# Channel norm inside the scan program instead of in programs of its own

## The edit

The norm becomes steps (`mean`, `centre`, `square`, `variance`, `deviation`, `scale`) that the three engines' heads in `mamba` call between their own steps, in both layers. Only block 0 of the norm stands ahead of the head's first projection, the other seven are spread behind it, and all eight stand ahead of the first block of scans in each engine's order. The squares are made by one VectorE multiplication of both halves instead of two ScalarE activations, into three buffers instead of two. The first load is half an image. `layer_norm` goes away, and `Combine` of layer 0 no longer holds a norm; there every second group instead of every third is added by ScalarE, as in layer 1.

```diff
+    NB, W = 2 * BATCH, TOK // (2 * BATCH)
+    def __init__(self, nc, m, L, new, space, eps, arrived, x_in):
+        self.nc, self.m, self.eps, self.arrived, self.x_in = nc, m, eps, arrived, x_in
+        self.sem = {k: new(f"{L}_norm_{k}") for k in ("mean", "cent", "sq", "var", "ln", "rstd", "norm")}
+        W = self.W
+        self.sq = space[:, 0:6 * W].rearrange("p (b i w) -> p b i w", b=3, i=2)
+        self.rs = space[:, 6 * W:9 * W].rearrange("p (b w) -> p b w", b=3)
...
+    def x_there(self, eng, q):
+        eng.wait_ge(self.x_in[q if q < 2 else q // 2 + 1], 16)
+    def mean(self, pe, q):
+        nc, sem, ones = self.nc, self.sem, self.m["ones_c"]
+        wait(pe, sem["cent"], q - 1)
+        self.x_there(pe, q)
+        nc.tensor.matmul(self.mean_ps(q), ones[:], self.x(q)[:, 0], start=True, stop=False)
+        nc.tensor.matmul(self.mean_ps(q), ones[:], self.x(q)[:, 1], start=False, stop=True).then_inc(sem["mean"], 1)
+    def centre(self, dve, q):
+        self.x_there(dve, q)
+        dve.wait_ge(self.sem["mean"], q + 1)
+        self.nc.vector.tensor_tensor(self.block_of(q), self.halves(self.x(q)), self.both(self.mean_ps(q)), ALU.subtract
+                                     ).then_inc(self.sem["cent"], 1)
+    def square(self, dve, q):
+        dve.wait_ge(self.sem["cent"], q + 1)
+        wait(dve, self.sem["var"], q - 2)
+        self.nc.vector.tensor_tensor(self.halves(self.sq[:, q % 3]), self.block_of(q), self.block_of(q), ALU.mult
+                                     ).then_inc(self.sem["sq"], 1)
+    def variance(self, pe, q):
+        nc, sem, ones = self.nc, self.sem, self.m["ones_c"]
+        wait(pe, sem["ln"], q - 1)
+        pe.wait_ge(sem["sq"], q + 1)
+        nc.tensor.matmul(self.var_ps(q), ones[:], self.sq[:, q % 3, 0, :], start=True, stop=False)
+        nc.tensor.matmul(self.var_ps(q), ones[:], self.sq[:, q % 3, 1, :], start=False, stop=True).then_inc(sem["var"], 1)
+    def deviation(self, act, q):
         nc, sem, rs = self.nc, self.sem, self.rs
-        if q < self.NB:
-            act.wait_ge(sem["cent"], q + 1)
-            wait(act, sem["var"], q - 1)
-            for i in range(2):
-                nc.scalar.activation(self.rows(self.sq[:, q % 2, i, :]), self.block_of(q)[:, i], ACT.Square
-                                     ).then_inc(sem["sq"], 1)
-        if 0 < q <= self.NB:
-            b = q - 1
-            act.wait_ge(sem["var"], b + 1)
-            wait(act, sem["norm"], b - 2)
-            nc.scalar.activation(rs[:, b % 3, :], self.var_ps(b), ACT.Ln, bias=self.eps).then_inc(sem["ln"], 1)
-            act.wait_ge(sem["ln"], b + 1)
-            nc.scalar.activation(rs[:, b % 3, :], rs[:, b % 3, :], ACT.Exp, scale=-0.5).then_inc(sem["rstd"], 1)
-def layer_norm(nc, m, L, eps, tok=None, loads=(), x_in=None, settled=()):
-    def ready(eng, q):
-        if x_in and q % 2 == 0:
-            eng.wait_ge(x_in[q // 2], 16)
-    with ExitStack() as ctx:
-        norm = Norm(nc, m, L, ctx, ctx.enter_context(semaphores(nc)), eps, 0, ready, tok)
-        block = ctx.enter_context(nc.Block())
-        @block.sync
-        def _(sp):
-            for dst, src, s in loads:
-                sp.dma_start(dst, src).then_inc(s, 16)
-            for s in settled:
-                sp.wait_ge(s, 16)
-        @block.tensor
-        def _(pe):
-            for q in range(norm.steps):
-                norm.tensor(pe, q)
-        @block.vector
-        def _(dve):
-            norm.vector_heads(dve)
-            for q in range(norm.steps):
-                norm.vector(dve, q)
-        @block.scalar
-        def _(act):
-            nc.scalar.preload_act_table_set(EXP_LN)
-            for q in range(norm.steps):
-                norm.scalar(act, q)
+        act.wait_ge(sem["var"], q + 1)
+        wait(act, sem["norm"], q - 2)
+        nc.scalar.activation(rs[:, q % 3, :], self.var_ps(q), ACT.Ln, bias=self.eps).then_inc(sem["ln"], 1)
+        act.wait_ge(sem["ln"], q + 1)
+        nc.scalar.activation(rs[:, q % 3, :], rs[:, q % 3, :], ACT.Exp, scale=-0.5).then_inc(sem["rstd"], 1)
+    def heads(self, tok):
+        for b in range(BATCH):
+            self.nc.vector.memset(self.m["Xn"][:, b * IMG:b * IMG + 1], 0.0)
+            self.nc.vector.tensor_copy(self.m["Xn"][:, b * IMG + 1:b * IMG + PAD], tok)
+    def scale(self, dve, q):
+        dve.wait_ge(self.sem["rstd"], q + 1)
+        self.nc.vector.tensor_tensor(self.block_of(q), self.block_of(q), self.both(self.rs[:, q % 3, :]), ALU.mult
+                                     ).then_inc(self.sem["norm"], 1)
...
+        norm = Norm(nc, m, L, new, sb("space", [P, 9 * Norm.W])[:], eps, arrived, x_in)
...
+            norm.mean(pe, 0)
+            pe.wait_ge(arrived["pack"], 16)
             nc.tensor.matmul(bank(0, P), par("xdt", 4), par("dtw", 4), start=True, stop=True).then_inc(s_tok, 1)
-            pe.wait_ge(s_fold, 3)
+            norm.mean(pe, 1)
+            norm.variance(pe, 0)
+            norm.mean(pe, 2)
+            pe.wait_ge(s_fold, 1)
             nc.tensor.matmul(bank(1, 1), fold[:, 0, :], par("tok"), start=True, stop=True).then_inc(s_tok, 1)
+            pe.wait_ge(norm.sem["norm"], 1)
             u_in(0, 0, range(5))
             z_in(0, 0)
+            norm.variance(pe, 1)
             pe.wait_ge(s_tok, 4)
             project_dt(0, 0)
             pe.wait_ge(sem["zs"], 1)
             project_bc(0, 0)
-            pe.wait_ge(s_zero, 4)
+            norm.mean(pe, 3)
+            norm.variance(pe, 2)
+            pe.wait_ge(arrived["ident"], 16)
+            add_relu(0)
+            pe.wait_ge(s_fold, 3)
+            add_log(0)
             nc.tensor.matmul(tok_ps, w_dt[:], tok[:, 0:1], start=True, stop=True).then_inc(s_tok, 1)
-            for k in range(Q):
-                nc.tensor.matmul(ps[:, 5, k:k + 1], w_b[:, k, :], tok[:, 0:1], start=True, stop=True)
-            add_relu(0)
-            add_log(0)
             u_in(1, 0, range(5))
+            norm.mean(pe, 4)
+            norm.variance(pe, 3)
+            norm.mean(pe, 5)
             project_dt(1, 1)
             pe.wait_ge(sem["bc_out"], 1)
             project_bc(1, 1)
-            spread_b(0, 0, 0)
+            norm.variance(pe, 4)
+            pe.wait_ge(arrived["gate"], 16)
+            for i in range(2):
+                mm = nc.tensor.matmul(gate_ps, m["ones_c"][:], router[:, i, D:WIDE], start=(i == 0), stop=(i == 1))
+            mm.then_inc(s_gate, 1)
+            for k in range(Q):
+                nc.tensor.matmul(first_b[:, k:k + 1], w_b[:, k, :], tok[:, 0:1], start=True, stop=True)
+            norm.mean(pe, 6)
+            norm.variance(pe, 5)
+            pe.wait_ge(arrived["same"], 16)
             pe.wait_ge(tsem["w"], 1)
-            mm = nc.tensor.matmul(ps[:, 5, Q:2 * Q], same[:, 0:P], tok[:, 12:16], start=True, stop=True)
-            mm.then_inc(s_tok, 1)
+            nc.tensor.matmul(first_w, same[:, 0:P], tok[:, 12:16], start=True, stop=True).then_inc(s_tok, 1)
             add_relu(1)
             add_log(1)
+            norm.mean(pe, 7)
+            norm.variance(pe, 6)
+            norm.variance(pe, 7)
+            pe.wait_ge(norm.sem["cent"], Norm.NB)
+            spread_b(0, 0, 0)
             pe.wait_ge(s_tok, 7)
...
+            nc.scalar.activation(ln_one[:, 0:1], m["ones"][:, 0:1], ACT.Ln).then_inc(s_negA, 1)
+            act.wait_ge(arrived["pack"], 16)
             nc.scalar.activation(negA[:, 1, :], par("A"), ACT.Exp).then_inc(s_negA, 1)
-            act.wait_ge(s_negA, 1)
+            act.wait_ge(s_negA, 2)
             nc.scalar.mul(negA[:, 0, :], negA[:, 1, :], -1.0).then_inc(s_negA, 1)
-            nc.scalar.activation(ln_one[:, 0:1], m["ones"][:, 0:1], ACT.Ln).then_inc(s_negA, 1)
-            act.wait_ge(s_negA, 3)
             nc.scalar.mul(ln_one[:, 1:2], ln_one[:, 0:1], -1.0).then_inc(s_negA, 1)
-            act.wait_ge(s_tok, 2)
+            act.wait_ge(s_tok, 1)
             nc.scalar.copy(w_dt[:], bank(0, P)).then_inc(s_tok, 1)
+            norm.deviation(act, 0)
             nc.scalar.preload_act_table_set(SILU)
+            act.wait_ge(s_tok, 3)
             nc.scalar.activation(tok[:, 0:1], bank(1, 1), ACT.Silu, bias=par("conv_b")).then_inc(s_tok, 1)
             silu_u(0, 0)
             silu_z(0, 0)
@@ -557,21 +536,25 @@
             for step in steps(0)[2:]:
                 step()
             take_bc(0, ())
-            act.wait_ge(s_tok, 5)
-            of_tok = softplus_heads(nc, act, tsem, {k: tok[:, 2 + q:3 + q] for q, k in enumerate("arefgl")},
-                                    tok_ps, par("dt_b"), 0)
+            norm.deviation(act, 1)
             act.wait_ge(s_negA, 4)
             take_dt(0, ())
-            for step in of_tok:
+            act.wait_ge(s_tok, 5)
+            for step in softplus_heads(nc, act, tsem, {k: tok[:, 2 + q:3 + q] for q, k in enumerate("arefgl")},
+                                       tok_ps, par("dt_b"), 0):
                 step()
+            norm.deviation(act, 2)
```

(154 more changed lines are left out.)

12 lines of the change are left out of this document (removed).

## The program it belongs to

```python
def _ln_c(v, eps=1e-06):
    m = jnp.mean(v, axis=1, keepdims=True)
    s = jnp.var(v, axis=1, keepdims=True)
    return (v - m) / jnp.sqrt(s + eps)
...
x = x + _L0_conv_ref(_ln_c(x), ...)      # pixel shuffle, in_proj, conv, silu, scan over 2304 pixels an image, out_proj
t = _to_tokens(x)
t = t + _L0_ffn_ref(_ln_t(t), ...)       # top 2 of 8 experts
x = _from_tokens(t, x)
x = x + _L1_conv_ref(_ln_c(x), ...)
...
```

## Baseline

| what | value |
|---|---|
| median of 3 runs | 1747.29 us (1746.45 to 1750.07) |
| profiled execution | 1744.42 us, span 1742.4 us |
| share of the span, PE / VectorE / ScalarE / GpSimd | 83% / 68% / 55% / 67% |
| first matmul of the first mean; first copy that waits for the weights' pack | 6.01 us; 9.14 us |
| two halves of a mean (four matmul instructions, 128x288) | 1.13 us |
| Ln, Exp, of 128x288 | 0.39 us, 0.44 us |
| scale (VectorE, 128x576) | 0.75 us |
| VectorE and GpSimd busy in 60 to 500 us (440 us) | 425.44 us, 434.26 us |
| dw sent, factors asked for, first block starts (layer 0) | 42.42 us, 44.75 us, 54.70 us |

### Its profile

How to read it: one execution, slowest core, us unless ns; L and a number is a source line. 1 busy time by engine, 2 the same in 40 slices (tenths; PEclk the granted TensorE clock), 3 DMA queues, 4 the chain that set the end, 5 groups by cost and what they waited for, 6 DMA issues and landing times. The chain is left out here.

```text
span 1742.4 us, 27103 instructions
## 1 busy us (share of the span) xinstructions
PE 1444.0 (83%) x8076; PEld 986.2 (57%) x8077; DVE 1190.2 (68%) x1145; ACT 955.5 (55%) x1878; POOL 1167.6 (67%) x750
## 2 busy tenths in 40 slices
PE   7677778778757999999976777777777768999996
PEld 5333333333334999999964333333333344999996
DVE  3799999999967222222233999999999966444443
ACT  5788888888843111111136888888888732101112
POOL 0699999999972344444300999999999942455541
PEclk9999999999989999999988999999999988999998
DMA  2886886787739111111143787787678644111115
GB/s 108 186 177 157 175 177 159 169 176 160 171 95 402 31 37 36 36 36 36 28 149 71 172 175 169 160 175 175 156 175 177 149 180 182 43 49 46 48 44 176
DMA packets 73161, 227.58 MB, mean 131 GB/s; under 512 B 12065, under 2 KB 23201, under 8 KB 63649
## 3 DMA queue, kind: packets, MB, share of 16 engines
q1 hardware_dynamic: 63584, 199.81, 46.9%
q0 software_dynamic: 9536, 27.27, 4.9%
HBM read 188.04 MB, written 38.99 MB: 130 GB/s over the span
## 5 line engine op out<-in xcount | busy, mean ns | idle before, releaser
L642 DVE TENSOR_TENSOR_SCAN L_h<-ps,L_h 128x770 f32<-128x770 f32 x384 | 658.5, 1747 | 25.5 <-ACT ps L526 24.8
L713 POOL TENSOR_TENSOR L_h<-L_h,L_cbq 128x1536 f32<-128x1536 f32 x192 | 607.7, 3177 | 12.0 <-DVE L_h L642 12.0
L526 ACT ACTIVATE ps<-L_dwq,L_negA 128x384 f32<-128x384 f32 x768 | 413.0, 573 | 132.7 <-DVE L_h L642 119.2
L723 POOL TENSOR_TENSOR L_h<-L_dwq,L_cbq 128x1152 f32<-128x1152 f32 x96 | 292.1, 3043 | 32.0 <-DMA L_cbq<-cb_rows 32.0
L386 PE MATMUL ps<-L_h,same 128*32 128x384 f32 x1536 | 184.3, 508 | 73.9 <-POOL L_h L713 73.8
L1382 ACT ACTIVATE L0e_hT<-ps 128x512 f32<-128x512 f32 x86 | 51.4, 597 | 268.0 <-PE ps L1347 268.0
L1400 DVE COPY Xn<-L_w 128x2048 f32 x86 | 107.7, 1254 | 121.0 <-PE ps L1347 109.6
L629 DVE TENSOR_TENSOR L_h<-L_dwq,ps 128x1536 f32<-128x1536 f32 x96 | 166.1, 1731 | 15.0 <-DMA L_dwq<-dw_rows 15.0
L376 PE MATMUL ps<-L_u,wp 128*128 128x384 f32 x288 | 134.3, 549 | 32.1 <-DVE L_h L629 32.0
L1347 PEld LDWEIGHTS ps<-L0e_xT,Xn 128*128 128x128 f32 x1376 | 158.7, 194 | 2.7 <-DVE L0e_xT L1393 1.7
L1347 PE MATMUL ps<-L0e_xT,Xn 128*128 128x128 f32 x1376 | 158.9, 277 | 1.4 <-DVE L0e_xT L1393 1.4
(11 more groups left out here) (278 smaller groups left out, 2125.4 us busy)
## 6 DMA issues: line engine op xcount, KB each, us to landing
L_dwq<-dw_rows SPq DMA_DIRECT2D x192, 384.0 KB, 6.4
L_cbq<-cb_rows SPq DMA_DIRECT2D x192, 288.0 KB, 10.9
dw_rows<-L_dw SPq DMA_DIRECT2D x48, 384.0 KB, 2.3
L_w<-in_up SPq DMA_DIRECT2D x16, 1024.0 KB, 13.3
L_w<-in_down SPq DMA_DIRECT2D x8, 1024.0 KB, 31.0
L_w<-results SPq DMA_DIRECT2D x32, 256.0 KB, 6.2
L_w<-in_down SPq DMA_DIRECT2D x8, 512.0 KB, 26.7
tok_rows<-Xn POOLq DMA_DIRECT2D x4, 768.0 KB, 10.8
```

Of the source, the lines that this page charges most:

```text
L526: nc.scalar.activation(da(c), dwq[:, r, c % Q, 0, :], ACT.Exp, scale=negA[:, 0, c:c + 1]).then_inc(sem["da"], 1)
L642: nc.vector.tensor_tensor_scan(h_pair(r, j), da_pair(j), h_pair(r, j), 0.0, ALU.mult, ALU.add).then_inc(sem["scan"], 1)
L713: nc.gpsimd.tensor_tensor(hc[:, Q * k:Q * k + Q, :], driven(r, k), spread(cbq[:, r, k, :]), ALU.mult).then_inc(sem["hc"], 1)
L723: nc.gpsimd.tensor_tensor(driven(r, k)[:, g:Q], dwq[:, r, g:Q, 1, :], cbq[:, r, Q + 3 - k, :].unsqueeze(1).to_broadcast([P, Q - g, T]), AL ...
```

## On the chip

New time over old: 0.9899, so faster.

The changed kernel took 1729.99 us (median of 4 runs, 1728.74 to 1734.01), the kernel before 1748.35 us (4 runs, 1746.45 to 1750.07). The ratio is 0.9899 with an interval of 0.9879 to 0.9919: 18 us faster, between 14 and 21.

A forecast was written before the change was run, and what follows sets the result against it. Nothing at its peak: norms and heads are chains between three engines, each head ending in a wait for factors. Layer 0 saves 5.7 us, layer 1 5.9 us, GpSimd perhaps one more, together 11.6 to 13 us: 1734.8 us, range 1727 to 1742.

The forecast's parts named there:

- combine or norm ahead of the head goes: Layer 1, first load of results to head: 43.3 us with the norm in the combine, 20.0 us of it go.
- first projection of layer 0 earlier: Layer 0's head: projection needs only pack, fold and norm block 0, so starts at 13.9 us, 16.1 us earlier.
- block 0 of the norm ahead of layer 1's projection: Layer 1's head: it also pays 3.7 us for this block before its projection.
- from the first projection to the factors: Both heads, ahead of dw: one variance, one mean and a wait for the Ln add about 3.4 us.
- from the factors to the first block: Both heads, after dw: 4 means, 5 variances and some 15 VectorE operations, tied by waits, add 7.0 us.
- GpSimd's early start: Head's end: GpSimd's first operation, bound by its transfer and not the norm, may give back one more microsecond.
- The other side: Both heads: in-order queues with a waiting norm step add 12 us of uncounted stalls, time 1749 us; slower given 0.04.

## Review

### Why the prediction was right, and where its sum was off

**The main cause: the norm runs in the wait for the spread factors.** Before, in both layers, the eight blocks of the norm stood in a row ahead of the head, and later the head asked for its factors and VectorE stood idle for 6.5 us until they landed. The change puts seven of the eight blocks behind the first projection, so that the factors are asked for earlier (at 28.58 us instead of 44.75 us in layer 0) and the rest of the norm runs while they travel. The first block of scans starts at 47.88 us instead of 54.70 us, and the way from the first experts' results to layer 1's first block takes 62.0 us instead of 69.2 us. With all eight blocks put ahead of the projection again and every other part of the change kept, the kernel took 1748.0 us against 1747.7 us for the kernel before (ratio 0.9996, 0.9984 to 1.0008): without the overlap nothing of the gain is left. (There the row of the norm ended 2.9 us later than before, since VectorE makes the squares too, but without the hand-over between programs layer 0's projection started only 0.5 us later, at 30.60 us.) With layer 0 alone changed it took 1742.4 us, with layer 1 alone 1741.7 us: the layers hold alike parts. With the squares back on ScalarE it took 1733.4 us against 1729.4 us on the same chip, so at most a small part is theirs. No run tried the third buffer of squares by itself.

**The range and the direction.** I forecast 1734.8 us in a range of 1727 to 1742 and a gain of 12.5 us; 1729.99 us and 18 us were measured, and 1729.43 us in a second measurement. Point by point, from the traces (layer 0, layer 1):

| term of the sum | forecast | measured |
|---|---|---|
| combine or norm ahead of the head goes | none, -20.0 | none, -19.8 |
| first projection of layer 0 earlier | -16.1, none | -14.9, none |
| block 0 of the norm ahead of layer 1's projection | none, +3.7 | none, +3.8 |
| from the first projection to the factors | +3.4, +3.4 | -1.3, -0.4 |
| from the factors to the first block | +7.0, +7.0 | +9.4, +9.1 |
| sum | -5.7, -5.9 | -6.8, -7.2 |

The measured terms are differences of starts: in layer 0 the projection at 30.10 and 15.21 us, the factors at 41.71 and 25.54 us, the block at 54.70 and 47.88 us; in layer 1 the head at 928.97 - 885.65 = 43.3 us and 903.11 - 879.63 = 23.5 us behind the first request, then the projection 2.1 and 5.9 us, the factors 10.7 and 10.3 us, the block 13.1 and 22.3 us behind the step before each. The two sums, 11.6 us forecast and 14.0 us measured, came near partly by luck: in each layer one way was priced 4 to 5 us too long and the next 2 us too short.

**The term of the combine** (the time that goes when the combine no longer holds a norm) was right to 0.2 us. It was read from the same combine without a norm in layer 1, which is the best kind of row: the thing itself, run elsewhere in the same kernel.

**The first projection of layer 0 came 1.3 us later than forecast** (15.21 us against 13.9 us). I had counted one mean and one variance behind the weights' pack. In the order of the program two means and one variance stand there, and their six matmul pairs took 1.16 to 1.33 us each, where the same pairs took 0.65 us from 17.57 us on. The profile's clock row reads 1.00 for this stretch all the same, so the row alone would have misled here.

**The way from the first projection to the factors was mis-sized by 4 to 5 us in each layer.** I had added the norm's matmuls (3.4 us) to the row of before, and the way became shorter. The larger part is that these matmuls cost almost nothing; the smaller is that the row of before ran partly at half the clock. Timeline of the kernel before, TensorE at the start of layer 0's head and at both first projections:

```profile
28.44 0.58 PE L402 MATMUL ps<-gates,ones_c 128*128 128x8 f32 x4 [2.48 <-PEq L64]
...
30.10 3.55 PE L343 MATMUL ps<-Xn,L_fold 128*128 128x192 f32 x10
...
931.06 3.26 PE L343 MATMUL ps<-Xn,L_fold 128*128 128x192 f32 x10
```

Table by stretches, first of the kernel before and then of the changed one (length, busy time and instructions of each engine, granted clock, DMA share, GB/s):

```profile
core 0: us, PE busy (x) PEld busy (x) DVE busy (x) ACT busy (x) POOL busy (x), PEclk, DMA share, GB/s
30.00:33.65 3.65, 3.65 (x13) 3.65 (x13) 0.08 (x4) 2.15 (x6) 0.00 (x0) 0.50 0.00 0
```

```profile
core 0: us, PE busy (x) PEld busy (x) DVE busy (x) ACT busy (x) POOL busy (x), PEclk, DMA share, GB/s
15.20:17.10 1.90, 1.90 (x13) 1.90 (x14) 1.87 (x5) 0.54 (x2) 0.00 (x0) 1.00 0.02 3
```

The granted clock was 0.50 (1.2 GHz) in the kernel before, whose TensorE had stood idle for 2.5 us at the hand-over between the two programs, and its ten matmuls took 3.55 us. In the changed kernel TensorE comes from the norm's matmuls without a pause, the clock was 1.00 (2.4 GHz), and the ten took 1.87 us. In the kernel with the norm in a row TensorE had stood idle for 1.65 us and they took 3.28 us in layer 0 and 3.57 us in layer 1. The Trainium skill ("Trainium Architecture — The Big Picture", section "What this means for kernel authors") says that TensorE runs at 1.2 or 2.4 GHz depending on recent activity; this trace agrees, with those two levels.

What the clock is worth can be read from ways without norm in them. In the kernel before and in the one with the norm in a row, the way from projection to factors took 10.7 us where about 3 us of it were at half the clock (layer 1 of the first, layer 0 of the second), and 11.6 us where about 6 us were (the other layer of each). Drawn out to no half clock that is about 9.8 us, an estimate. So the clock took about 1.8 us off in layer 0 and 0.9 us in layer 1, and the norm's matmuls added about 0.5 us to the 9.8 us, not 3.4 us: the way took 10.3 us in both layers. They ran beside ScalarE's steps of the head, which was busy for 6.41 of the 6.70 us from 17.00 to 23.70 us.

**The way from the factors to the first block was mis-sized by 2.4 and 2.1 us**, and I had not seen why it could be: GpSimd's first operation of the scans needs only transfers and starts at 44.57 us, in the middle of VectorE's last scales. I had even given GpSimd's early start one microsecond of gain. Two scales of 0.75 us took 3.88 us together, and in layer 1 a copy of 16 columns took 2.51 us instead of 0.17 us. With GpSimd's first operation held back until VectorE's copy was done they took 1.45 us and 0.17 us, and the first block came 2.7 us earlier in layer 0 and 2.0 us in layer 1.

**Why 18 us and not the 14.0 us of the two ways** is not settled, so the forecast's terms account for 14.0 us and the rest of the gain is not explained by them. The kernels with one layer changed gained 5.3 and 6.0 us, near the forecast terms, and their sum of 11.3 us is below the whole. What the records offer is the granted clock, averaged over the span: 0.964 in 28 timed runs of the kernel before, 0.969 in the ten of the changed kernel. Within the kernels of this study a run with a clock 0.001 higher was 0.64 us shorter (correlation -0.63 over 68 runs; kernel by kernel the slope lies between 0.03 and 1.0 us), so 0.005 go with some 3 us. That is a correlation, and it can't simply be added to the 14.0 us. In the traces the two ways themselves hold such a difference: the clock was 0.92 up to layer 0's first block and 0.87 on layer 1's way in the kernel before, 1.00 and 0.91 in the changed one. Over the whole span that is about 0.0045, an estimate, and its time is in the 14.0 us already. The stages of unchanged code moved either way, by up to 2.7 us. The two traces differ by only 10.9 us and should not be taken for the gain: the one of the kernel before had an unusually high clock (0.970) and a short time (1744.4 us), the one of the changed kernel a low clock for it (0.966) and its longest time (1734.0 us).

**The other side** that I named, twelve more microseconds of stalls in the two heads, did not come: the stalls beyond the sum were GpSimd's hold, 2.4 and 2.3 us.

### What to carry to other kernels

A stage that ends in a fixed wait for a transfer is worth a look for work that is not needed to start the transfer: put only what the transfer needs ahead of it and the rest behind, and count the gain as what fits into the wait, here 7 us of some 20 us of norm in each layer. When matmuls move, read the granted clock of the rows that are priced, and compare the durations of like matmuls: ten that took 3.55 us at 0.50 took 1.87 us at 1.00. One trace doesn't settle which level a stretch will have: layer 1's head followed 1.82 us of idle time of TensorE in six of the traces, and ran at 1.00 in four and at 0.50 in two. And look at which engine's operation starts by a transfer alone: it will begin in the middle of the moved work.

### What the hardware did that I had not expected

A GpSimd operation on SBUF held VectorE until it ended: two scales that read both inputs from SBUF took 3.88 us instead of 1.45 us, and a copy of 128x16 took 2.51 us instead of 0.17 us, and each ended within 0.7 us of the end of GpSimd's operation. In the run where both started together, VectorE's product with one input in PSUM kept its 1.75 us beside GpSimd's 2.64 us. The Trainium skill ("SBUF — State Buffer", section "Who interferes with whom") states this as a rule: VectorE and GpSimd share a pair of ports as an exclusive lock, which concerns VectorE instructions with two SBUF inputs or in a two-port mode, and not those with at most one SBUF input outside it. The scales with two SBUF inputs and the product with one agree with it; the copy was held too, but the profile doesn't show in which mode it ran.

TensorE's granted clock was at half (0.50, 1.2 GHz) behind idle times of 1.65, 2.48 and 3.46 us. Where the projection followed the norm's matmuls without such a gap, it was at 1.00 (2.4 GHz). The length of the gap alone doesn't tell it: behind 1.82 us, at the start of layer 1's head, the clock stayed at 1.00 in the traces of the changed kernel (both), of the one with GpSimd held back and of the one with the norm in a row, and fell to 0.50 in those with layer 1 alone changed and with the squares on ScalarE, where the way to the projection took 2.5 and 2.7 us longer.
